# Two-layer graph and feed-forward kernel: graph stage in chunks of 256 rows, adjacency loaded as int32

## Chip, cores and metric

One Trainium2 chip, all 8 cores; each core takes 2 of the 16 graphs and the cores don't talk to one another. The metric is the device time in microseconds of the slowest core.

## What is computed

```python
def gnn(x, relation, weight, bias):          # x: layernorm of the input, (16, 512, 128)
    masks = (relation[None] == rel_ids[:, None, None, None]).astype(x.dtype)   # 4 relations
    h = jnp.einsum('rbnm,bmd->rbnd', masks, x)
    y = jnp.einsum('rbnd,rdo->bno', h, weight)
    return y + bias

def step(h, _):                              # 30 times
    h = h + 0.01 * jnp.tanh(h)
    h = h * jax.nn.sigmoid(h)
    h = _layernorm(h, ln_w, ln_b)
    h = jnp.einsum('bsc,dc->bsd', h, W) + b
    return (h, None)

x = x + gnn(_layernorm(x), adj, weight, bias)
x = x + scan(step, _layernorm(x), 30 steps)
```

The adjacency is int32, 16 x 512 x 512; its values are compared with 1 to 4.

## The kernel before

A core holds its two graphs (B = 2) in 4 row tiles of 128 each (T = 4). Two tiles make a chunk (TPC = 2), so there are four chunks (C = 4): 0 and 1 of graph 0, 2 and 3 of graph 1. Every engine runs a list of instructions in program order, and semaphores join them.

**Loads.** SyncE issues x of graph 0 in two halves, the identity, the ffn weights, the layernorm columns, the ffn bias, x of graph 1, the graph bias and the graph weights (L207 to L214). GpSimd issues the adjacency, two loads for a graph, and these cast int32 to bf16 on the way (`load_adj`, L230 to L233); the loads of graph 1 stand behind the first rstd operations in GpSimd's list.

**Graph stage.** VectorE takes the statistics of x (`stats_of_x`), GpSimd the power -1/2 (`graph_rstd1`), VectorE normalises and splits x into two float16 parts (`normalise_x`, L458 to L472) and compares the adjacency with each relation (`compare`, L474 to L480, 1024 values a partition in one instruction). TensorE sums the masks against both parts, for a whole graph of 512 rows at once (`sum_masks`, L311 to L324), into one PSUM bank a relation. ScalarE copies each sum out (`copy_h`, L397 to L401). TensorE multiplies by the relation's weights (`times_weights`, L326 to L337), first for chunks 0 and 1, then, after the sums of graph 1, for chunks 2 and 3. GpSimd has meanwhile added the graph bias to x (`add_gnn_bias`, L253 to L260) and split the ffn bias into three bf16 parts (`split_bias`, L262 to L275). VectorE adds x and takes the second statistics (`add_x`, L482 to L489), GpSimd the power (`graph_rstd2`), VectorE normalises (`normalise_h`, L491 to L499). The order is written out by hand for each engine.

**Scan.** Each of the 30 steps of a chunk is a chain over the engines: tanh (ScalarE, L414), u (VectorE, L540), silu (ScalarE, L419), statistics (VectorE, L444), the variance and its power (GpSimd, L286 and L290; for chunk 3 the variance on VectorE, L564), transposes (TensorE, L368), a copy (ScalarE, L424), the product (TensorE, L377), its scaling (VectorE, L553), the bias (TensorE, L386). The four chunks are interleaved by the table `ORDER` (L24 to L40): each engine repeats its row of the table, and an entry says how many steps behind the chunk is. `run_scan` (L189) walks it and leaves out what was issued ahead for step 0.

In the last step the scaling is followed at once by a wait for that chunk's bias and the final sum:

```python
                if step == N_ITERS - 1:

                    dve.wait_ge(s_h[c], N_ITERS)
                    nc.vector.tensor_tensor(chunk_of(x1, c), h_ps[c], chunk_of(x1, c), ALU.add)\
```

The banks: chunk results and transposes lie in eight different banks, the relation sums in banks 4 to 7. Ahead of the masks TensorE runs ten matmuls of zeros and ones to warm up (L340).

Of the kernel before, what the change touches and what calls it, by code (L numbers as in the profile page):

```python
# [7 lines left out]
F32 = mybir.dt.float32  # L8
F16 = mybir.dt.float16
# [31 lines left out]

VAR_ON_DVE = tuple(c for stage, c, _ in ORDER["dve"] if stage == "var")
# [5 lines left out]
def build(nc, x, adj_t, gnn_weight, gnn_bias, ln_columns, ffn_w, ffn_b, units, out):  # L48
# [16 lines left out]
    WARM_UP = 10  # L65

    with ExitStack() as ctx:
# [21 lines left out]
        adjT = sb("adjT", [P, B, T, N], BF16)  # L89
        masks = sb("masks", [P, B, R, T, N], F16)  # L90
# [3 lines left out]
        hT = sb("hT", [P, B, R, N])  # L94
# [8 lines left out]
        ident = sb("ident", [P, P])  # L103
# [4 lines left out]
        wT = sb("wT", [P, D])  # L108
        wT_scaled = sb("wT_scaled", [P, D])
        w2 = sb("w2", [P, D])  # L110
        ln_col = sb("ln_col", [P, 2])
        gnn_bias_rows = sb("gnn_bias_rows", [P, D])
# [4 lines left out]
        x_biased = sb("x_biased", [P, B, T, D])  # L117
# [5 lines left out]
        def bank(i, tiles):  # L123
            return psum[:, i, 0:tiles * D].rearrange("p (j d) -> p j d", d=D)
# [5 lines left out]
        warm_ps = bank(7, T)  # L130
        w2_ps = psum[:, 0, 0:D]
        wlnb_ps = psum[0:1, 1, 0:D]

        s_x = [sems(f"s_x{b}", HALVES) for b in range(B)]
        s_adj = [sems(f"s_adj{b}_", HALVES) for b in range(B)]
        s_w = sem("s_w")
        s_wg = sem("s_wg")
        s_ident = sem("s_ident")
# [8 lines left out]
        s_x_biased = sem("s_x_biased")  # L147
        s_gnn_bias = sem("s_gnn_bias")
# [7 lines left out]
        s_masks = sem("s_masks")  # L156
        s_h_sum = sem("s_h_sum")
        s_hT = sem("s_hT")
# [30 lines left out]
        def run_scan(engine, stages, first=()):  # L189


            for n in range(N_ITERS + MOST_STEPS_BEHIND):
                for name, c, behind in ORDER[engine]:
                    step = n - behind
                    if 0 <= step < N_ITERS and not (step == 0 and c < CPB and name in first):
                        stages[name](c, step)
# [4 lines left out]
        def _(sp):  # L201
            def load_x(b):
                for half in range(HALVES):
                    own = slice(half * HT, (half + 1) * HT)
# [24 lines left out]
        def _(pool):  # L229
# [49 lines left out]
            for b in range(B):  # L279
                add_gnn_bias(b)  # L280
# [323 lines left out]
```

## Time and profile before

| | |
|---|---|
| median of 3 runs | 183.03 us (182.62 to 183.34) |
| span of the profiled execution, slowest core (core 4) | 181.5 us |
| spans of the eight cores | 179.2 to 181.5 us |
| mean granted TensorE clock of core 4 | 0.969 |
| busy share of the span | TensorE 88%, VectorE 85%, ScalarE 69%, GpSimd 64% |

The profile gives of its own execution the span, from the first to the last instruction of a core; its time is counted beside the three runs, whose median stands 1.5 us above the span. TensorE is PE (its weight loads are PEld), VectorE DVE, ScalarE ACT, GpSimd POOL, SyncE SP; a q behind a name is that engine's queue for issuing. A busy share is a mean over a graph stage of some 36 us and a scan of some 140.

### The profile page before, as it was taken

To read this page: it belongs to the slowest core of one execution; us is meant where nothing else is said; L and a number is where in the kernel's file an instruction comes from. 1 tells how busy PE (TensorE), PEld (TensorE's weight loads), DVE (VectorE), ACT (ScalarE), POOL (GpSimd) and SP (SyncE) were. 2 spreads that over 40 slices of the span, in tenths; PEclk is the share of its full clock that TensorE was granted. 3 is DMA by queue.
4 is the path that set the end of the run, shared out by engine and by line. 5 is a ranking of instruction groups with operands and counts; after the bars stand their busy time and mean duration, and the time that the engine had idled before them with its cause. 6 is when DMAs were issued, how large, how long until landed. Compare 5 with 4: busy or idle time off the path is not lost.

```text
span 181.5 us, 3226 instructions; the slowest of 8 cores (179.2 to 181.5 us)
## 1 busy us (share of the span) xinstructions
PE 159.1 (88%) x982; PEld 113.1 (62%) x982; DVE 154.2 (85%) x462; ACT 124.6 (69%) x370; POOL 116.5 (64%) x234
## 2 busy tenths in 40 slices
PE   7259999969999999999999999999999999999961
PEld 2023674847776666766676666666777777776640
DVE  2189985387999999999999999999999999999973
ACT  3000416266888888888888888888888888888840
POOL 4404595134777777777777777777777777777741
PEclk9956999996999999999999999999999999999998
DMA  4891000000000000000000000000000000000012
GB/s 61 99 257 31 0 2 4 0 0 0 7 0 0 0 0 5 0 0 0 4 0 2 2 0 4 0 0 0 0 5 2 0 2 4 0 0 0 0 34 87
DMA packets 2564, 2.77 MB, mean 15 GB/s; under 512 B 497, under 2 KB 1906, under 8 KB 2546
## 3 DMA queue, kind: packets, MB, share of 16 engines
q0 software_dynamic: 576, 1.05, 4.6%
q1 hardware_dynamic: 1970, 1.51, 2.6%
q8 instruction: 8, 0.13, 0.3%
q14 instruction: 10, 0.08, 0.1%
HBM read 3.08 MB, written 0.52 MB: 20 GB/s over the span
## 4 chain that ended last, share of the span: by engine, by line
PE 65%; DVE 17%; ACT 7%; DMA 5%; issue 4%; POOL 0%; POOLq 0%
PE psum L377 25%; PE psum L368 14%; PE psum L386 12%; PE psum L320 9%; DVE psum L553 8%; DVE u L540 6%; ACT tanh_out L414 6%; DMA adjT<-adj_t 5%; PE psum L333 4%; DVE stats L444 1%; DVE x L558 1%; ACT v L419 0%; POOL rstd L250 0%; DVE h L497 0%; DVE xn L462 0%
## 5 line engine op out<-in xcount | busy, mean ns | idle before, releaser
L290 POOL TENSOR_TENSOR rstd<-var,minus_half 128x2 f32<-128x2 f32 x120 | 83.4, 703 | 8.3 <-DVE var L564 0.8
L377 PE MATMUL psum<-w,vT 128*128 128x128 f32 x480 | 82.0, 294 | 0.5 <-ACT vT L424 0.5
L377 PEld LDWEIGHTS psum<-w,vT 128*128 128x128 f32 x480 | 63.8, 193 | 5.3 <-ACT vT L424 0.9
L414 ACT ACTIVATE tanh_out<-psum 128x256 f32<-128x256 f32 x116 | 44.5, 383 | 19.8 <-PE psum L386 19.2
L553 DVE TENSOR_TENSOR psum<-psum,rstd 128x256 f32<-128x256 f32 x120 | 51.1, 426 | 4.4 <-PE psum L377 0.6
L368 PE MATMUL psum<-ident,v 128*128 128x128 f32 x240 | 50.2, 291 | 4.8 <-ACT v L419 1.1
L444 DVE BATCH_NORM_STATS2 stats<-v 128x6 f32<-128x256 f32 x120 | 50.9, 424 | 0.3
L540 DVE SCALAR_TENSOR_TENSOR u<-tanh_out,psum 128x256 f32<-128x256 f32 x116 | 47.5, 409 | 4.1 <-ACT tanh_out L414 0.4
L419 ACT ACTIVATE v<-u 128x256 f32<-128x256 f32 x120 | 49.5, 412 | 1.7 <-DVE u L540 1.7
L424 ACT ACTIVATE vT<-psum 128x256 f32<-128x256 f32 x120 | 44.7, 372 | 3.5 <-PE psum L368 3.4
L286 POOL TENSOR_SCALAR var<-stats 128x2 f32<-128x2 f32 x90 | 19.6, 218 | 34.1 <-DVE stats L444 34.1
L386 PE MATMUL psum<-bias,ones 128*128 128x256 bf16 x120 | 34.3, 286 | 7.7 <-DVE psum L553 3.7
L368 PEld LDWEIGHTS psum<-ident,v 128*128 128x128 f32 x240 | 26.0, 142 | 16.1 <-ACT v L419 15.7
L386 PEld LDWEIGHTS psum<-bias,ones 128*128 128x128 bf16 x120 | 11.6, 97 | 24.6 <-DVE psum L553 20.2
L400 ACT ACTIVATE hT<-psum 128x512 f32<-128x512 f32 x8 | 4.8, 598 | 19.3 <-PE psum L320 19.3
L320 PE MATMUL psum<-masks,x_hi 128*128 128x512 f16 x32 | 11.2, 436 | 5.3 <-DVE x_hi L467 5.3
L320 PE MATMUL psum<-masks,x_lo 128*128 128x512 f16 x32 | 10.9, 427 | 0.0
L244 POOL TENSOR_TENSOR rstd<-var,minus_half 128x2 f32<-128x2 f32 x4 | 2.8, 704 | 10.8 <-DVE var L449 10.8
L320 PEld LDWEIGHTS psum<-masks,x_hi 128*128 128x128 f16 x32 | 3.4, 109 | 10.2 <-DVE masks L479 6.4
L479 DVE TENSOR_SCALAR masks<-adjT 128x1024 f16<-128x1024 bf16 x16 | 5.7, 414 | 3.5 <-DMA adjT<-adj_t 3.5
L333 PEld LDWEIGHTS psum<-wg,hT 128*128 128x128 f32 x64 | 7.6, 192 | 0.5 <-issue 0.2
L333 PE MATMUL psum<-wg,hT 128*128 128x128 f32 x64 | 7.8, 278 | 0.0
(41 smaller groups left out, 52.1 us busy)
## 6 DMA issues: line engine op xcount, KB each, us to landing
adjT<-adj_t POOLq DMA_DIRECT2D x4, 256.0 KB, 8.5
x<-x SPq DMA_DIRECT2D x4, 128.0 KB, 5.1
out<-x SPq DMA_DIRECT2D x4, 128.0 KB, 1.9
wg<-gnn_weight SPq DMA_DIRECT2D x1, 256.0 KB, 7.7
ident<-units SPq DMA_DIRECT2D x1, 64.0 KB, 8.2
wT<-ffn_w SPq DMA_DIRECT2D x1, 64.0 KB
gnn_bias_rows<-gnn_bias SPq DMA_DIRECT2D x1, 64.0 KB, 5.5
bias<-part SPq DMA_DIRECT2D x3, 0.2 KB, 1.7
```

Source lines behind the costliest of these rows:

```text
L290: nc.gpsimd.tensor_tensor(rstd[:, c], var[:, c], minus_half[:, 0:TPC], ALU.pow)\
L320: last = nc.tensor.matmul(hT_ps[r], part_of_x[:, b, i, :], masks[:, b, r, i, :], start=(i == 0 and part_of_x is x_hi), stop=(i == T - 1 an ...
L333: last = nc.tensor.matmul(y_ps[c][:, t, :], hT[:, b, r, j * P:(j + 1) * P], wg[:, r, :], start=(r == 0 and t == 0), stop=(r == R - 1 and t ...
L368: last = nc.tensor.transpose(vT_ps[c][:, t, :], v[:, c, t, :], ident[:, :])
L377: last = nc.tensor.matmul(h_ps[c][:, t, :], vT[:, c, t, :], w2[:, :], start=(t == 0), stop=(t == TPC - 1))
L386: nc.tensor.matmul(h_ps[c], ones3[:, :], bias3[:, :].unsqueeze(1).broadcast_to([P, TPC, D]), start=False, stop=True, skip_group_check=True ...
L414: nc.scalar.activation(tanh_out[:, c], src, ACT.Tanh).then_inc(s_tanh[c], 1)
L419: nc.scalar.activation(v[:, c], u[:, c], ACT.Silu).then_inc(s_v[c], 1)
L424: nc.scalar.activation(vT[:, c], vT_ps[c], ACT.Identity).then_inc(s_vT[c], 1)
L444: return nc.vector.bn_stats(st.rearrange("p t s -> p (t s)"), src.rearrange("p t d -> p d t"))
L540: nc.vector.scalar_tensor_tensor(out=u[:, c], in0=tanh_out[:, c], scalar=TANH_SHARE, in1=h0[:, c] if step == 0 else h_ps[c], op0=ALU.mult, ...
L553: nc.vector.tensor_tensor(h_ps[c], h_ps[c], over_features(rstd[:, c]), ALU.mult)\
```

## The change

The graph stage is cut into chunks of 256 rows throughout: masks, sums, copies and weight products are made for one chunk at a time. TensorE's order is sums of 0, of 1, products of 0, sums of 2, products of 1, sums of 3, products of 2 and of 3. The adjacency is loaded as int32 by eight loads of 0.26 MB on the queues of SyncE and ScalarE, and ScalarE converts it to bf16. The constants come in two loads. The graph bias is a matmul of a row of ones into the bank of the products. Step 0 of chunks 0, 1 and 2 is issued ahead of `run_scan`. The final sum takes the place that u would have in a 31st step. A chunk's result and its transposes share one bank, and there are eight warm-up matmuls.

```diff
+FIRST_CHUNKS = 3
-    WARM_UP = 10
+    WARM_UP = 8
+    OWN = TPC * P
...
-        h_ps = [bank(4 * (c // CPB) + c % CPB, TPC) for c in range(C)]
-        vT_ps = [bank(4 * (c // CPB) + CPB + c % CPB, TPC) for c in range(C)]
-        hT_ps = [psum[:, 4 + r, :] for r in range(R)]
-        y_ps = [bank(2 + c, TPC) for c in range(C)]
+        h_ps = [tiles_of(c, 0) for c in range(C)]
+        vT_ps = [tiles_of(c, TPC) for c in range(C)]
+        y_ps = h_ps
+        hT_ps = [psum[:, C + r, 0:OWN] for r in range(R)]
...
@@ sync
+            load_x(0, 0)
+            load_x(0, 1)
+            load_adj(0, 1)
+            sp.dma_start(row_in[:, :], rows).then_inc(s_rows, 16)
+            load_adj(1, 1)
+            sp.dma_start(consts[:, :], columns).then_inc(s_consts, 16)
+            for half in range(HALVES):
+                load_x(1, half)
+            for c in range(CPB, C):
                 for half in range(HALVES):
+                    load_adj(c, half)
...
@@ gpsimd
-            graph_rstd1(0)
-            load_adj(1)
-            graph_rstd1(1)
             for b in range(B):
-                add_gnn_bias(b)
-            split_bias()
+                graph_rstd1(b)
...
+            graph_rstd2(0)
+            first_step(0)
+            graph_rstd2(1)
+            split_bias()
+            graph_rstd2(2)
+            first_step(1)
+            first_step(2)
+            graph_rstd2(3)
...
@@ tensor
+            def add_gnn_bias(c):
+                pe.wait_ge(s_rows, 16)
+                pe.wait_ge(s_ones_row, 1)
...
+                nc.tensor.matmul(y_ps[c], ones_row[:, :], row_in[:, D:2 * D].unsqueeze(1).broadcast_to([1, TPC, D]),
+                                 start=True, stop=False)
+            def sum_masks(c, r, halves):
+                b = c // CPB
+                for half in halves:
+                    if half == 0 and c >= 1:
+                        pe.wait_ge(s_hT[c - 1], r + 1)
...
+                            last = nc.tensor.matmul(hT_ps[r], part_of_x[:, b, i, :], masks[:, c, r, i, :],
...
             for c in range(CPB):
-                times_weights(c, 0)
-            sum_masks(0, 1, R - 1)
-            for c in range(CPB):
-                for r in range(1, R):
-                    times_weights(c, r)
+                add_gnn_bias(c)
             for half in range(HALVES):
                 for r in range(R):
-                    sum_masks(1, half, r)
-
-            pe.wait_ge(s_hT, R + CPB)
+                    sum_masks(0, r, [half])
+            for r in range(R):
+                sum_masks(1, r, range(HALVES))
+            prepare_w2()
+            add_gnn_bias(2)
+            pe.wait_ge(s_wg, 16)
+            for r in range(R):
+                times_weights(0, r)
+            for r in range(R):
+                sum_masks(2, r, range(HALVES))
+            add_gnn_bias(3)
+            for r in range(R):
+                times_weights(1, r)
+            for r in range(R):
+                sum_masks(3, r, range(HALVES))
             for c in range(CPB, C):
                 for r in range(R):
                     times_weights(c, r)
...
+            for c in range(FIRST_CHUNKS):
+                step_turn(c, 0)
+            for c in range(FIRST_CHUNKS):
+                step_product(c, 0)
...
@@ scalar
+            for c in range(CPB):
+                act.dma_start(adj_in[:, c, 0:HT], adj_t[:, c, 0:HT]).then_inc(s_adj[c][0], 16)
+            act.dma_start(wg[:, :, :], gnn_weight).then_inc(s_wg, 16)
...
+            def convert(c):
+                for half in range(HALVES):
+                    own = slice(half * HT, (half + 1) * HT)
+                    act.wait_ge(s_adj[c][half], 16)
+                    nc.scalar.activation(adjT[:, c, own], adj_in[:, c, own], ACT.Identity).then_inc(s_conv[c], 1)
...
+            convert(0)
+            convert(1)
+            for r in range(R):
+                copy_h(0, r)
+            convert(2)
+            convert(3)
             for r in range(R):
                 copy_h(1, r)
+            step_tanh(0, 0)
+            for r in range(R):
+                copy_h(2, r)
+            step_silu(0, 0)
+            for r in range(R):
+                copy_h(3, r)
+            step_tanh(1, 0)
+            step_silu(1, 0)
+            step_tanh(2, 0)
+            step_silu(2, 0)
+            for c in range(FIRST_CHUNKS):
+                step_copy(c, 0)
...
@@ vector
             compare(0, 0, range(1, R))
             normalise_x(0, 1)
             compare(0, 1, range(R))
+            compare_all(1)
             prepare_w()
             stats_of_x(1)
+            compare_all(2)
             for half in range(HALVES):
                 normalise_x(1, half)
             finish_w()
+            compare_all(3)
...
             def step_u(c, step):
+                if step == N_ITERS:
+                    dve.wait_ge(s_h[c], N_ITERS)
+                    nc.vector.tensor_tensor(chunk_of(x1, c), h_ps[c], chunk_of(x1, c), ALU.add)\
+                        .then_inc(s_sum[c], 1)
+                    return
...
+            add_x(0)
+            normalise_h(0)
+            step_u(0, 0)
+            add_x(1)
+            step_stats(0, 0)
+            normalise_h(1)
+            add_x(2)
+            step_u(1, 0)
+            normalise_h(2)
+            step_stats(1, 0)
+            step_u(2, 0)
+            step_stats(2, 0)
+            add_x(3)
+            normalise_h(3)
```

## Rows read from the trace of the kernel before

**Rows 1.** Chain of waits in order of time: start us, us, what

```profile
1.23 8.39 DMA adjT<-adj_t
...
11.05 8.97 PE psum L320 x28
...
25.25 6.91 PE psum L320 x32
32.16 3.58 PE psum L333 x32
```

**Rows 2.** Stretches of one microsecond: engines' busy time, PEclk granted, DMA share, GB/s

```profile
2.00:3.00 1.00, 1.00 (x3) 0.30 (x2) 0.00 (x0) 0.21 (x2) 0.66 (x2) 1.00 0.70 225
10.00:11.00 1.00, 0.00 (x0) 0.00 (x0) 0.93 (x5) 0.00 (x0) 0.00 (x0) 0.50 1.13 293
...
15.00:16.00 1.00, 1.00 (x4) 0.30 (x2) 0.96 (x6) 0.00 (x0) 0.03 (x1) 0.50 0.04 8
...
41.00:42.00 1.00, 1.00 (x6) 0.94 (x6) 0.69 (x2) 0.36 (x1) 0.92 (x3) 0.50 0.00 0
...
43.00:44.00 1.00, 1.00 (x7) 0.81 (x7) 0.79 (x3) 0.69 (x2) 0.00 (x0) 0.50 0.00 0
```

**Rows 3.** Timeline of the graph stage: start us, us, engine, line

```profile
1.33 4.45 PE L341 MATMUL psum<-ones 128*128 128x512 bf16 x10 [1.33 <-DVE ones L440]
...
5.55 0.43 DVE L444 BATCH_NORM_STATS2 st<-x 128x6 f32<-128x256 f32 x1 [1.72 <-DMA x<-x]
...
9.64 0.43 DVE L479 TENSOR_SCALAR masks<-adjT 128x1024 f16<-128x1024 bf16 x1 [3.45 <-DMA adjT<-adj_t]
...
17.32 2.55 POOL L258 TENSOR_TENSOR x_biased<-x,gnn_bias_rows 128x512 f32<-128x512 f32 x2
17.36 1.38 DVE L467 TENSOR_SCALAR x_hi<-xn 128x256 f16<-128x256 f32 x1
...
21.70 2.96 POOL L265 CAST part<-bias 1x128 bf16<-1x128 f32 x1 [1.84 <-DVE bias L512]
21.76 2.75 DVE L479 TENSOR_SCALAR masks<-adjT 128x1024 f16<-128x1024 bf16 x8
...
26.07 0.28 POOL L274 CAST part<-rest 1x128 bf16<-1x128 f32 x1
```

**Rows 4.** Timeline of VectorE in the last three waves of the scan

```profile
166.83 0.43 DVE L553 TENSOR_TENSOR psum<-psum,rstd 128x256 f32<-128x256 f32 x1
...
171.41 0.43 DVE L553 TENSOR_TENSOR psum<-psum,rstd 128x256 f32<-128x256 f32 x1
...
177.88 0.42 DVE L553 TENSOR_TENSOR psum<-psum,rstd 128x256 f32<-128x256 f32 x1
...
178.68 0.42 DVE L558 TENSOR_TENSOR x<-psum,x 128x256 f32<-128x256 f32 x1 [0.38 <-PE psum L386]
```

**Rows 5.** Costliest groups, ScalarE's copy of a relation sum: busy us, mean ns

```profile
L400 ACT ACTIVATE hT<-psum 128x512 f32<-128x512 f32 x8 | 4.8, 598 | 19.3 <-PE psum L320 19.3
```

**Rows 6.** Timeline of TensorE in the scan: a bias matmul and its successor

```profile
46.61 0.28 PE L386 MATMUL psum<-bias,ones 128*128 128x256 bf16 x1
...
46.73 0.38 PE L368 MATMUL psum<-ident,v 128*128 128x128 f32 x2
```

**Rows 7.** Timeline between the stages: chunks 2 and 3 enter the scan

```profile
35.77 0.42 DVE L487 TENSOR_TENSOR x<-psum,x_biased 128x256 f32<-128x256 f32 x1 [0.62 <-PE psum L333]
...
36.94 0.72 POOL L250 TENSOR_TENSOR rstd<-var,minus_half 128x2 f32<-128x2 f32 x1 [1.03 <-DVE var L449]
...
38.20 0.42 DVE L540 SCALAR_TENSOR_TENSOR u<-tanh_out,h 128x256 f32<-128x256 f32 x1
38.32 0.42 ACT L414 ACTIVATE tanh_out<-h 128x256 f32<-128x256 f32 x1 [0.51 <-DVE h L497]
...
38.66 0.42 ACT L419 ACTIVATE v<-u 128x256 f32<-128x256 f32 x1
...
39.21 0.42 DVE L444 BATCH_NORM_STATS2 stats<-v 128x6 f32<-128x256 f32 x1
```

More of the change, by code:

```diff
@@ L8 @@
 F32 = mybir.dt.float32
+I32 = mybir.dt.int32
 F16 = mybir.dt.float16
@@ L45, with build @@
 LAST_ORDER = (0, 1, 2, 3)
-def build(nc, x, adj_t, gnn_weight, gnn_bias, ln_columns, ffn_w, ffn_b, units, out):
+def build(nc, x, adj_t, gnn_weight, columns, rows, out):
     P, B, T, D = x.shape
@@ L189, in run_scan @@
         def run_scan(engine, stages, first=()):
-            for n in range(N_ITERS + MOST_STEPS_BEHIND):
+            for n in range(N_ITERS + 1 + MOST_STEPS_BEHIND):
                 for name, c, behind in ORDER[engine]:
                     step = n - behind
-                    if 0 <= step < N_ITERS and not (step == 0 and c < CPB and name in first):
+                    if 0 <= step < N_ITERS + (name == "u") and not (step == 0 and c < FIRST_CHUNKS and name in first):
                         stages[name](c, step)
@@ L308, in prepare_w2 @@
                 nc.tensor.matmul(w2_ps, centre[:, :], wT_scaled[:, :], start=True, stop=True)
-                nc.tensor.matmul(wlnb_ps, ln_col[:, 1:2], wT[:, :], start=True, stop=True).then_inc(s_prep_pe, 1)
-            def sum_masks(b, half, r):
-                if half == 0 and b >= 1:
-                    pe.wait_ge(s_hT, (b - 1) * R + r + 1)
-                pe.wait_ge(s_masks, (b * HALVES + half) * R + r + 1)
-                for part_of_x, written in ((x_hi, s_hi), (x_lo, s_lo)):
-                    pe.wait_ge(written, b * HALVES + half + 1)
-                    for i in range(half * HT, (half + 1) * HT):
-                        last = nc.tensor.matmul(hT_ps[r], part_of_x[:, b, i, :], masks[:, b, r, i, :],
-                                                start=(i == 0 and part_of_x is x_hi),
-                                                stop=(i == T - 1 and part_of_x is x_lo))
+                nc.tensor.matmul(wlnb_ps, ln_col[:, 1:2], wT, start=True, stop=True).then_inc(s_prep_pe, 1)
@@ new lines, in add_gnn_bias @@
+            def add_gnn_bias(c):
+                pe.wait_ge(s_rows, 16)
+                pe.wait_ge(s_ones_row, 1)
+                if c == C - 1:
+                    pe.wait_ge(s_bias, 1)
+                    pe.wait_ge(s_prep_dve, 2)
+                nc.tensor.matmul(y_ps[c], ones_row[:, :], row_in[:, D:2 * D].unsqueeze(1).broadcast_to([1, TPC, D]),
[5 more added lines that the diff above has]
+                        pe.wait_ge(s_hT[c - 1], r + 1)
+                    if c == 0:
+                        pe.wait_ge(s_masks[c], half * R + r + 1)
+                    elif half == 0:
+                        pe.wait_ge(s_masks[c], r + 1)
+                    for part_of_x, written in ((x_hi, s_hi), (x_lo, s_lo)):
+                        pe.wait_ge(written, b * HALVES + half + 1)
+                        for i in range(half * HT, (half + 1) * HT):
+                            last = nc.tensor.matmul(hT_ps[r], part_of_x[:, b, i, :], masks[:, c, r, i, :],
+                                                    start=(i == 0 and part_of_x is x_hi),
+                                                    stop=(i == T - 1 and part_of_x is x_lo))
```

174 lines of the change are left out of this document (63 added, 111 removed).

## The prediction, made blind

> **What bounds the kernel now.** I read the chain of waits in order of time first, because it says which work cannot move. The reader is to see three pieces ahead of the scan: the first adjacency load on the GpSimd queue (8.39 us), then TensorE from 11.05 us on with hardly a gap until the last weight products end at 35.74 (32.16 + 3.58) [rows 1]. So the graph stage waits for a load and then for TensorE. The work there is 64 mask matmuls of 512 columns, at 6.91 / 32 = 0.216 us once the clock is up, and 64 weight-product instructions at 3.58 / 32 = 0.112 us [rows 1]; the first 28 mask matmuls took 8.97 us instead of 28 x 0.216 = 6.05.
>
> The stretches of one microsecond explain those 2.9 us: after its idle time TensorE was granted 0.50, the 1.2 GHz level, still in 15 to 16 us, and it fell to 0.50 again from 41 to 44 us, where the scan begins. They also show the load rates: 225 GB/s at a 0.70 share of the DMA engines in 2 to 3 us, 293 GB/s in 10 to 11 us [rows 2].
>
> The timeline of the graph stage shows the warm-up matmuls from 1.33 to 5.78, the second half of x at 5.55, and the first mask at 9.64, held by the adjacency although x had long been there [rows 3]. From that mask to the first matmul is 1.41 us (9.64 to 11.05).
>
> The timeline between the stages shows how a chunk enters the scan, and the tail of the timeline how it leaves. The scan between is periodic: VectorE's last product scaling of a wave stands at 166.83 and 171.41, a period of 4.58 us [rows 4]. Its order and forms are not changed, so I carry 30 periods over at the same length. The two ends are what the change can move.
>
> **The start of TensorE.** The adjacency (2.1 MB as int32 for a core) now goes by the SP and ACT queues. With x 0.52, weights 0.26 and constants 0.13 it is 3.0 MB. I take 290 GB/s from 2.1 us on, shared evenly by the two queues, as no copy there is cast by the software queue any more. SP has 0.13 + 0.13 MB of x, then 0.26, 0.26 of adjacency; ACT has 0.26, 0.26 and the weights. So the second half of x and the first adjacency half land at 2.1 + 0.52/0.29 = 3.9, say 4.1 us, the next two at 5.9, the fourth at 7.7, constants and the second graph's x at 9.1, chunk 2 at 10.9, chunk 3 at 12.7. At 225 GB/s the first becomes 4.6 and the last 15.7; both are bounds. ScalarE converts 512 values a partition in 0.60 us, the row of its copy of 512 [rows 5], which gives 4.75. The first compare has 512 values; whole ones of 1024 take 2.75 / 8 = 0.34 us [rows 3], so it lies between 0.17 and 0.34, and 0.21 is taken. TensorE starts at 4.75 + 0.05 + 1.41 - 0.13 = **6.1 us instead of 11.05**. Statistics of x end at about 4.7 and don't hold it.
>
> **TensorE's order.** Each mask matmul now has 256 columns and there are 128. Nothing of 256 columns with 16-bit weights stands back to back in the trace. The nearest row is the bias matmul, 256 columns in bf16 at 46.61, with the next start at 46.73: 0.12 at most, 0.108 if half of 0.216 [rows 6]. I take 0.108, thus 3.45 us a chunk, the same total. Upper end: 0.16, if the load of the 128 weights shows behind every matmul (half a 512-column matmul more a quarter). Bias by TensorE: four matmuls of 256 columns in float32, each two instructions of twice 0.112, 0.45 us each; two lie ahead of the first masks. Weight products of a chunk: 16 x 0.112 = 1.8.
>
> The half clock costs 2.9 us before. The idle time behind the warm-up shrinks from 5.3 us (5.78 to 11.05) to about 1.2 (eight of ten matmuls end at 4.9) [rows 3], part of it filled by bias matmuls, so I keep half of it, 1.5, with 0 and 2.9 as ends. Then: chunk 0 sums 6.1 to 11.1; chunk 1 to 14.6; ffn weights and bias 0.9 to 15.5; products of 0 to 17.3; sums of 2 to 20.8; bias 21.25; products of 1 to 23.05; sums of 3 to 26.5; **products of 2 to 28.3; of 3 to 30.1**, where 35.74 stood.
>
> What hides the rest: ScalarE converts chunk 3 by 14.1 and copies the sums of chunk 1 by 15.4, while TensorE wants them at 17.3. These copies are queued behind the conversion, so a late last load would hold them. VectorE has both halves of the second graph's x split by 16.9. With no cold start TensorE would ask from 15.8 on, so that 1.1 of the 1.5 us would come back. The copies of chunk 2 stand behind the first tanh, and end one by one ahead of the sums that need the bank. The removed GpSimd additions (1.3 us each) were off the path.
>
> **GpSimd's place.** The bias split now stands between the second and third chunk's rstd. Its first cast took 2.96 us [rows 3]. It ran from 21.70 to 24.66, and VectorE's eight compares from 21.76 to 24.51; the last cast ended at 26.35, so the other four took 1.7. Likewise x_hi took 1.38 us beside GpSimd's 2.55 us of additions [rows 3]. I read both as one engine waiting for the other, and a cast alone as 0.28; the split then runs 26.3 to 28.3, with VectorE doing no compare, and hides ahead of 29.5. If the 2.96 belongs to the cast itself, the third rstd is 1.4 us late; this end is kept.
>
> The Trainium skill, "SBUF — State Buffer", section "SBUF: two separate sides", states that VectorE in its fast mode and GpSimd hold a shared port pair as an exclusive lock for a whole instruction. By that rule the split costs nothing here, by the other reading 1.4 us.
>
> **The entry ladder.** Here most of the gain is lost again. VectorE's written order puts chunk 2's whole first step ahead of chunk 3's x addition: it waits for 28.3, although chunk 3 follows at 30.1. From rows 7: addition to rstd start 1.17 (35.77 to 36.94), rstd 0.72, to the tanh 0.66 (37.66 to 38.32). So x of chunk 2 at 28.35, rstd 29.52 to 30.24, tanh 30.90; u 0.47 on, 31.37; silu 0.46 on, 31.83; statistics 0.55 on, 32.38; x of chunk 3 at 32.72; rstd 33.89 to 34.61 (GpSimd is just free of chunk 2's own); tanh of chunk 3 at **35.3, against 38.32** [rows 7]: 3.0 of TensorE's 5.6 us are left. The last chunk to enter sets the wave; the clock's fall in that stretch is carried over as it is.
>
> **The tail.** In the last step VectorE waits for each bias matmul behind its own scaling. The last scaling would stand at 171.41 + 4.58 = 175.99; it stands at 177.88, and the sum at 178.68 [rows 4]. With the sum moved to where u would stand, 1.9 us go. Between 1.4 (four stores closer together) and 2.2.
>
> **Sum.** -3.0 - 1.9 = -4.9: span 181.5 to 176.6. The 183.03 median is 1.5 above the span, and I keep that: **178.1 us**.
>
> **Rivals.**
> (B) TensorE warm at the start and between the stages: 1.1 more at the start and half of 41 to 44 us, 1.1 to 1.5, between the stages [rows 2]: about 175.7. For it: far less idle time at the start. Against: between 30.1 and 35.7 TensorE has only six transposes and products of three chunks to do.
> (C) The same path, with one term later: GpSimd's 1.4; or loads at 225 GB/s; or x's second half at 5.55 as now; or all 2.9 us of half clock: 179.5 to 181.5.
> (D) Slower: a weight load that shows behind every 256-column matmul. All 128 stand ahead of the ladder, so 0.16 adds 6.7: 184.8. It decides from 0.108 + 4.9 / 128 = 0.146 us on. Against it: the 0.12 of rows 6, and the full 0.216 of the 512-column ones that hides every load.
> (E) Slower by late adjacency: VectorE and ScalarE take it all in order, and the copies of chunk 1 wait for the last load. It would have to land at about 21 instead of 12.7 us, under 160 GB/s; both rates of rows 2 speak against it.
> (F) The change doesn't do what it says: the load isn't what TensorE waits for, and its start stays beyond 9 us. Then 181 to 182. Only x landing still later than 5.55 would do that.
>
> The Trainium skill, "TensorE: Matmul & The Clock Gate", section "HAM oscillation — how this bites in real kernels", warns that idle gaps between bursts of matmuls put the array back to half clock. It speaks against (B): a second cold stretch where one stands now changes nothing, and two would cost another 1.1 to 1.5 us of the time above.
>
> **Chances.** Forecast 0.50, B 0.13, C 0.22, D 0.05, E 0.03, F 0.07. The range from 175.6 to 181.3 takes in the forecast, B and nearly all of C. A difference of 0.5%, 0.9 us, is about what a measurement of this kernel can tell from none. Faster by more: forecast, B and most of C, 0.83; within: F and a rest of C, 0.09; slower: D and E, 0.08.
>
> **What would show it.** The first mask matmul near 6.1; 128 of them about 0.108 apart when warm; the end of the last weight products near 30; VectorE idle ahead of chunk 3's addition with GpSimd and ScalarE as releasers; chunk 3's first tanh near 35.3; a period of 4.58; and the last addition 0.8 behind the last scaling with no wait ahead of that. It is wrong if the period changes, if 256-column starts are 0.15 apart, or if TensorE waits for copies behind a conversion.

## The result, and the profile after

The changed kernel takes 187.16 us (median of 4, 185.43 to 187.99) against 183.19: ratio 1.0206, 95% interval 1.0172 to 1.024. Forecast were 178.1 us and a range of 175.6 to 181.3. The slowest core is core 5 with a span of 185.3 us; the others have 181.0 to 184.1.

The 3.8 us between the spans (181.5 on core 4 before, 185.3 on core 5 after) lie in two places. TensorE's first mask matmul stands at 13.27 us instead of 11.05; from there to the last weight products pass 26.3 us instead of 24.7, of which 1.24 are two of the bias matmuls that TensorE has taken over. From the last products to the last addition it is 143.5 us after and 143.4 before: what the new tail gives, the entry into the scan takes.

The chain of waits in order of time, core 5, up to the scan (start us, us, what); it answers to [rows 1]:

```profile
2.09 9.14 DMA row_in<-rows
11.27 2.07 PE psum L316 x4
13.34 9.91 PE psum L333 x64
...
24.41 1.98 PE psum L343 x16
26.39 3.49 PE psum L333 x32
29.88 0.62 PE psum L316 x2
...
35.98 1.80 PE psum L343 x16
37.80 0.44 DVE x L530
```

The head of the chain is no longer the adjacency but a load of 1 KB: the two bias rows, fourth in SyncE's queue. Two graph-bias matmuls (L316, each two instructions in the trace) stand ahead of the first masks, and behind its warm-up, which ends at 4.94, TensorE does nothing until these rows are there. The timeline of the same stretch shows the rest; it answers to [rows 3]:

```profile
4.52 0.43 DVE L482 BATCH_NORM_STATS2 st<-x 128x6 f32<-128x256 f32 x1 [3.23 <-DMA x<-x]
4.76 0.63 ACT L421 ACTIVATE adjT<-adj_in 128x512 bf16<-128x512 int32 x1 [1.14 <-DMA adj_in<-adj_t]
...
9.11 0.43 DVE L482 BATCH_NORM_STATS2 st<-x 128x6 f32<-128x256 f32 x1 [3.96 <-DMA x<-x]
...
10.48 0.29 DVE L505 TENSOR_SCALAR x_hi<-xn 128x256 f16<-128x256 f32 x1
...
11.27 2.07 PE L316 MATMUL psum<-row_in,ones_row 1*128 1x256 f32 x4 [6.33 <-DMA row_in<-rows]
11.32 1.67 ACT L421 ACTIVATE adjT<-adj_in 128x512 bf16<-128x512 int32 x3 [5.93 <-DMA adj_in<-adj_t]
...
13.27 0.60 PE L333 MATMUL psum<-masks,x_hi 128*128 128x256 f16 x2
```

The first half of the adjacency is there at 4.76 (forecast were 4.1, and 4.75 for the end of its conversion, which comes at 5.39). But VectorE takes the statistics of both halves of x first, and the second half lands at 9.11 (5.55 before, 4.1 forecast). x_hi is written at 10.8; the bias matmuls then hold TensorE to 13.27. The stretches of one microsecond give the reason in their last two columns, DMA share and GB/s (PEclk ahead of them); they answer to [rows 2]:

```profile
2.00:3.00 1.00, 1.00 (x3) 0.30 (x2) 0.00 (x0) 0.88 (x1) 0.00 (x0) 1.00 0.94 288
3.00:4.00 1.00, 1.00 (x4) 0.42 (x3) 0.00 (x0) 0.61 (x2) 0.00 (x0) 1.00 0.94 110
4.00:5.00 1.00, 0.94 (x3) 0.04 (x1) 0.45 (x2) 0.24 (x1) 0.00 (x0) 1.00 0.76 102
5.00:6.00 1.00, 0.00 (x0) 0.00 (x0) 0.15 (x1) 0.39 (x1) 0.69 (x1) 1.00 0.91 176
6.00:7.00 1.00, 0.00 (x0) 0.00 (x0) 0.00 (x0) 0.00 (x0) 0.00 (x0) 1.00 0.87 189
7.00:8.00 1.00, 0.00 (x0) 0.00 (x0) 0.00 (x0) 0.00 (x0) 0.00 (x0) 1.00 1.03 148
8.00:9.00 1.00, 0.00 (x0) 0.00 (x0) 0.00 (x0) 0.00 (x0) 0.00 (x0) 0.92 0.67 86
9.00:10.00 1.00, 0.00 (x0) 0.00 (x0) 0.86 (x4) 0.00 (x0) 0.18 (x1) 0.50 0.97 205
...
12.00:13.00 1.00, 1.00 (x4) 0.52 (x2) 0.93 (x4) 0.99 (x2) 0.00 (x0) 0.50 1.06 400
```

From 3 to 9 us the DMA engines are 0.67 to 1.03 busy and move 86 to 189 GB/s; three microseconds later they move 400. From 2 to 9 us that is 1.1 MB in all, about 157 GB/s. The kernel before has the same weak stretch, in rows of the same view of core 4 that the prediction did not use:

```profile
4.00:5.00 1.00, 1.00 (x4) 0.32 (x3) 0.00 (x0) 0.00 (x0) 0.70 (x1) 1.00 0.41 12
...
6.00:7.00 1.00, 0.00 (x0) 0.00 (x0) 0.17 (x1) 0.00 (x0) 0.73 (x2) 1.00 1.02 97
```

The rest of the stage: at full clock 32 mask matmuls of 256 columns in 3.49 us, 0.109 each; a bias matmul 0.62; a chunk's products 1.98. The clock is granted at 0.50 until 19 us, for 5.7 us of sums. From 13.27 to the end of the products of chunk 3 (39.56) pass 26.3 us, 24.0 were forecast. Where the chunks enter the scan, the timeline of core 5 answers to [rows 7]:

```profile
35.82 3.74 PE L343 MATMUL psum<-wg,hT 128*128 128x128 f32 x32
...
37.80 0.42 DVE L530 TENSOR_TENSOR x<-psum,x 128x256 f32<-128x256 f32 x1 [1.28 <-PE psum L343]
...
38.98 0.80 POOL L255 TENSOR_TENSOR rstd<-var,minus_half 128x2 f32<-128x2 f32 x1 [1.36 <-DVE var L487]
...
40.45 0.42 ACT L437 ACTIVATE tanh_out<-h 128x256 f32<-128x256 f32 x1 [0.78 <-DVE h L540]
...
42.16 0.41 DVE L530 TENSOR_TENSOR x<-psum,x 128x256 f32<-128x256 f32 x1
...
44.68 0.42 ACT L437 ACTIVATE tanh_out<-h 128x256 f32<-128x256 f32 x1 [1.99 <-DVE h L540]
...
45.47 0.38 ACT L437 ACTIVATE tanh_out<-psum 128x256 f32<-128x256 f32 x1 [0.38 <-PE psum L397]
```

The first row is the products of chunks 2 and 3, whose end is the end of TensorE's graph stage (39.56). The two rows of line L530 are the additions of chunks 2 and 3, the last row is chunk 0's second tanh. From 37.80 to chunk 3's tanh at 44.68 pass 6.88 us; forecast were 6.92. The tail, VectorE, answers to [rows 4]:

```profile
168.02 0.43 DVE L595 TENSOR_TENSOR psum<-psum,rstd 128x256 f32<-128x256 f32 x1
...
172.61 0.43 DVE L595 TENSOR_TENSOR psum<-psum,rstd 128x256 f32<-128x256 f32 x1
...
181.81 0.42 DVE L595 TENSOR_TENSOR psum<-psum,rstd 128x256 f32<-128x256 f32 x1
182.14 0.89 DVE L578 TENSOR_TENSOR x<-psum,x 128x256 f32<-128x256 f32 x2
```

The period is 4.59 us still. Two periods behind 172.61 the last scaling would stand at 181.79; it stands at 181.81, so the stalls of the last wave are gone.

### The profile page after: what moved, and what is told of

Same layout as the page of the kernel before. It is cut to its first block, busy times and chain, and to the rows that moved or that the text cites. A ratio compares the mean times of both kernels' runs of the same rounds, so it can differ in the third digit from the quotient of the medians.

```text
span 185.3 us, 3390 instructions; the slowest of 8 cores (181.0 to 185.3 us)
## 1 busy us (share of the span) xinstructions
PE 162.6 (88%) x1052; PEld 121.2 (65%) x1052; DVE 152.3 (82%) x467; ACT 130.1 (70%) x386; POOL 109.0 (59%) x228
## 4 chain that ended last, share of the span: by engine, by line
PE 63%; DVE 16%; ACT 7%; DMA 5%; issue 4%; POOL 3%; SPq 1%; DVEq 0%
PE psum L388 23%; PE psum L379 13%; PE psum L397 12%; PE psum L333 9%; DVE psum L595 8%; ACT tanh_out L437 6%; DVE u L582 6%; DMA row_in<-rows 5%; PE psum L343 3%; POOL rstd L282 2%; PE psum L316 2%; DVE stats L482 1%; POOL rstd L255 1%; POOL var L278 1%; DVE h L540 1%
## 5 line engine op out<-in xcount | busy, mean ns | idle before, releaser
L282 POOL TENSOR_TENSOR rstd<-var,minus_half 128x2 f32<-128x2 f32 x120 | 83.4, 703 | 10.6 <-DVE var L601 3.1
L379 PE MATMUL psum<-consts,v 128*128 128x128 f32 x240 | 50.3, 292 | 6.4 <-ACT v L442 2.4
L379 PEld LDWEIGHTS psum<-consts,v 128*128 128x128 f32 x240 | 25.9, 142 | 18.0 <-ACT v L442 17.7
L397 PEld LDWEIGHTS psum<-bias,ones 128*128 128x128 bf16 x120 | 11.6, 96 | 23.7 <-DVE psum L595 19.1
L333 PE MATMUL psum<-masks,x_hi 128*128 128x256 f16 x64 | 13.9, 304 | 0.0
L333 PE MATMUL psum<-masks,x_lo 128*128 128x256 f16 x64 | 13.8, 302 | 0.0
L426 ACT ACTIVATE hT<-psum 128x256 f32<-128x256 f32 x16 | 5.6, 382 | 9.5 <-PE psum L333 9.4
L249 POOL TENSOR_TENSOR rstd<-var,minus_half 128x2 f32<-128x2 f32 x4 | 2.7, 690 | 14.0 <-DVE var L487 14.0
L255 POOL TENSOR_TENSOR rstd<-var,minus_half 128x2 f32<-128x2 f32 x4 | 2.9, 716 | 11.9 <-DVE var L487 11.9
L482 DVE BATCH_NORM_STATS2 st<-x 128x6 f32<-128x256 f32 x8 | 3.4, 430 | 7.3 <-DMA x<-x 7.2
L421 ACT ACTIVATE adjT<-adj_in 128x512 bf16<-128x512 int32 x8 | 4.5, 620 | 7.1 <-DMA adj_in<-adj_t 7.1
L316 PE MATMUL psum<-row_in,ones_row 1*128 1x256 f32 x8 | 3.5, 546 | 6.3 <-DMA row_in<-rows 6.3
```

The costliest lines, as they stand in the source:

```text
L282: nc.gpsimd.tensor_tensor(rstd[:, c], var[:, c], minus_half[:, 0:TPC], ALU.pow)\
L333: last = nc.tensor.matmul(hT_ps[r], part_of_x[:, b, i, :], masks[:, c, r, i, :], start=(i == 0 and part_of_x is x_hi), stop=(i == T - 1 an ...
L379: last = nc.tensor.transpose(vT_ps[c][:, t, :], v[:, c, t, :], ident)
L397: nc.tensor.matmul(h_ps[c], ones3[:, :], bias3[:, :].unsqueeze(1).broadcast_to([P, TPC, D]), start=False, stop=True, skip_group_check=True ...
L482: return nc.vector.bn_stats(st.rearrange("p t s -> p (t s)"), src.rearrange("p t d -> p d t"))
```

## The experiments

All times are medians, with the ratio to the kernel before on the same chip and its 95% interval; the ratio is estimated from the executions of both kernels and need not be the quotient of two medians. Where two kernels were measured on different chips, the ratios are what compares them. "Products to end" is the time from the last weight products to the last addition of one core.

**1 and 2. The bias rows.** In the first the rows are loaded first; in the second the bias matmuls also stand behind the sums of chunk 1.

```diff
+            sp.dma_start(row_in[:, :], rows).then_inc(s_rows, 16)
             load_x(0, 0)
...
# second kernel, TensorE
-            for c in range(CPB):
-                add_gnn_bias(c)
...            # sums of chunks 0 and 1
             prepare_w2()
+            for c in range(CPB):
+                add_gnn_bias(c)
```

> Change: the 1 KB load of the two bias rows is issued first on SyncE's queue instead of fourth. Theory S (the start): in the changed kernel TensorE's first mask matmul stands at 13.27 us on core 5 because two graph-bias matmuls ahead of it wait for these rows until 11.27 and then take 2.0 us at the half clock. With the rows early the first mask matmul starts when x_hi is written, at about 10.9, and the time falls by 1.5 to 2.4 us, to about 185.2. Rival E (the entry ladder): what sets the end is VectorE's written order from chunk 2's addition on, whose 6.9 us hang on the products of chunk 2, so an earlier start is passed on in full as well; only if VectorE or ScalarE are late by themselves (conversion of the second half at 11.3) would the time stay within 0.5 us of 187.2.

> Change: as the one before, and the bias matmuls of chunks 0 and 1 stand behind the sums of chunk 1. Theory S: nothing is ahead of the masks now, so start at about 10.9 as before it, but two float32 matmuls of 0.6 us go onto the path at full clock: 0.5 to 1.2 us slower than the kernel with rows first alone. If the bias matmuls kept the clock up in the earlier place, this shows as a longer cold stretch here. Rival: if the DMA engines, not the queue order, are late, both kernels are alike within 0.5 us.

Measured: 185.83 us (1.0146, 1.0101 to 1.0192) and 185.29 (1.0123, 1.0096 to 1.0149). The rows are there at 4.9 us and the bias matmuls are done ahead of the masks; the first mask matmul follows x_hi, on the slowest core at 11.8. So theory S holds for the wait, but 1.3 us came back instead of 1.5 to 2.4, as x's second half landed at 9.9 to 10.1 on the slow cores. The intervals of the first kernel and of the changed one overlap; that the wait is gone is in the trace, the size of its worth is uncertain. The second kernel's interval is clear of the changed one, but not of the first's: it was expected slower and isn't shown to be. Its bias matmuls lie at 19 to 22 us, and products to end is 142.4 us on its slowest core where the first has 143.5 (mean of eight cores 142.7 and 143.0); why wasn't separated.

**3. Chunk 3 enters earlier.**

```diff
             step_stats(1, 0)
+            add_x(3)
             step_u(2, 0)
+            normalise_h(3)
             step_stats(2, 0)
-            add_x(3)
-            normalise_h(3)
```

ScalarE takes chunk 3's tanh ahead of the three copies, GpSimd its power ahead of chunk 2's variance.

> Change: only the order in which the chunks enter the scan: chunk 3's addition, power, normalisation and tanh are moved ahead of chunk 2's u, variance and copies. Theory E (the ladder costs 2.4 us between the last products at 39.6 and chunk 3's tanh at 44.68, where it was 2.6 us before the change and is 5.1 now): tanh of chunk 3 moves to about 43.3 and the time falls by 1.0 to 1.4 us, to about 186.0. Rival: chunk 3 is not what sets the wave and the time stays within 0.4 us.

Measured: 187.9 us (1.0262, 1.0218 to 1.0306), no gain. The tanh did come 1.4 us earlier behind the products (3.7 us instead of 5.1), but from it to the last addition pass 141.5 us on core 1 instead of 138.3 (same core of the changed kernel). The timeline of that core shows who takes it back:

```profile
43.13 0.42 ACT L438 ACTIVATE tanh_out<-h 128x256 f32<-128x256 f32 x1 [0.77 <-DVE h L542]
...
43.87 2.93 PE L389 MATMUL psum<-w,vT 128*128 128x128 f32 x12 [1.02 <-ACT vT L448]
45.13 0.43 DVE L597 TENSOR_TENSOR psum<-psum,rstd 128x256 f32<-128x256 f32 x1 [1.70 <-PE psum L389]
...
46.59 0.42 PE L398 MATMUL psum<-bias,ones 128*128 128x256 bf16 x1
47.05 0.38 ACT L438 ACTIVATE tanh_out<-psum 128x256 f32<-128x256 f32 x1 [2.68 <-PE psum L398]
...
47.92 0.42 ACT L443 ACTIVATE v<-u 128x256 f32<-128x256 f32 x1 [0.18 <-DVE u L584]
```

Chunk 3's silu (last row) stands behind chunk 0's second tanh, that waits for chunk 0's bias, and the bias stands behind the products of all three early chunks, which TensorE takes in one block of 2.93 us with no scan work between. The edit itself moved that block back: ScalarE now takes the three copies that the block waits for behind chunk 3's tanh, at 43.45, 4.1 us behind the last products, where the changed kernel has them at 2.1, and the block then meets the half clock (2.93 us instead of 2.17). From chunk 0's second tanh (47.05) to the last addition pass 137.6 us, and 137.6 in the changed kernel (from 45.47 on core 5). So the wave follows that tanh and not chunk 3's: it stands 7.7 us behind the last products here and 5.9 there.

**4. The new tail alone, on the kernel before.**

```diff
-                if step == N_ITERS - 1:                      # in step_scale
-                    dve.wait_ge(s_h[c], N_ITERS)
-                    nc.vector.tensor_tensor(chunk_of(x1, c), h_ps[c], chunk_of(x1, c), ALU.add)\
...
+                if step == N_ITERS:                          # in step_u, run_scan one wave longer
+                    dve.wait_ge(s_h[c], N_ITERS)
+                    nc.vector.tensor_tensor(chunk_of(x1, c), h_ps[c], chunk_of(x1, c), ALU.add)\
...
```

> Change: the kernel before with only the last sums moved to the place of u in a 31st step. Theory T (the tail is worth what the rows of before say): the last scaling at 176.0 instead of 177.9 and the time 1.9 us shorter, about 181.2, between 1.4 and 2.2. Rival: the stores of four chunks or the last chain bound the end and less than 0.7 us is gained.

Measured: 181.82 us (0.9927, 0.99 to 0.9955), 1.4 us shorter, the lower end of what was expected. Products to end: 142.0 instead of 143.4. The last scaling isn't quite on the period: on core 5 it stands at 175.87, 0.36 behind 170.93 + 4.58.

**5. The adjacency by GpSimd's queue again.**

```diff
+            def load_adj(c, half):
+                own = slice(half * HT, (half + 1) * HT)
+                pool.dma_start(adjT[:, c, own], adj_t[:, c, own]).then_inc(s_adj[c][half], 16)
...
+            for c in range(CPB):
+                for half in range(HALVES):
+                    load_adj(c, half)
```

> Change: the changed kernel with the adjacency loaded as before, by GpSimd's queue with the cast to bf16 on the way (eight loads, those of chunks 2 and 3 behind the first powers), and no conversion on ScalarE; the rest of the change stays. Theory L (the int32 loads on the two hardware queues make the second half of x and the rows late): the second half of x lands at 4 to 6 us as in the kernel before instead of 6.6 to 9.1, the rows with it, and the first mask matmul stands at 8 to 10 us on the slowest core instead of 13.3; the time falls by 2.5 to 4.5 us. Rival (all loads are slow between 3 and 9 us whatever queue issues them): x lands as late as after the change and the time stays within 1 us of 187.2.

Measured: 184.25 us (1.0073, 1.0042 to 1.0105), 2.9 us shorter, the interval clear of the changed kernel's: theory L, though the second half of x still lands at 5.1 to 6.9, a little later than expected. The first mask stands at 8.0 to 11.6 us; on the slow cores the adjacency is what it waits for again.

**6 and 7. What stands ahead in the queues.** Both have the rows first. One holds every load behind chunk 0's back; one puts all loads on SyncE's queue in the order of need.

```diff
# one: held back
+            sp.dma_start(row_in[:, :], rows).then_inc(s_rows, 16)
             load_x(0, 0)
             load_x(0, 1)
             load_adj(0, 1)
+            sp.wait_ge(s_x[0][1], 16)
+            sp.wait_ge(s_adj[0][1], 16)
             load_adj(1, 1)
# ScalarE issues adjacency (1, 0) and the weights behind convert(0)
...
# other: one queue
+            sp.dma_start(row_in[:, :], rows).then_inc(s_rows, 16)
             load_x(0, 0)
+            load_adj(0, 0)
             load_x(0, 1)
             load_adj(0, 1)
+            load_adj(1, 0)
             load_adj(1, 1)
+            sp.dma_start(wg[:, :, :], gnn_weight).then_inc(s_wg, 16)
```

> Change: rows first, and every load behind chunk 0's is issued only when x of graph 0 and chunk 0's adjacency have landed. 0.78 MB are then in flight where 3.0 MB were. Theory C (the first loads are late because they share the DMA engines with the ones behind them): x's second half and chunk 0's adjacency have landed by 5 to 6 us, the first mask matmul stands at 7 to 8.5. What is behind may come too late for chunk 1 or 2, so the time may fall by 1 to 4 us. Rival D (the rate itself is low, 60 to 290 GB/s, in the first 6 us of loading, whoever shares it): second half of x still later than 7 us on the slowest cores and the time no better than with rows first, 185.8.

> Change: rows first, and all loads on SyncE's queue in the order of their need: x first half, adjacency first half of chunk 0, x second half, its second half, then the rest. Theory Q (two hardware queues that take turns make the packets slow, or let loads that are not needed yet go ahead): 0.39 MB are ahead of x's second half instead of 0.13 MB and as much of the other queue; the rate between 3 and 8 us rises above 290 GB/s and the second half of x lands by 6 us. Rival D (low rate in the first 6 us whoever shares it): the rate stays at 60 to 290 GB/s, the second half of x lands at 7 to 10 us, and the time is 185 to 187.

Measured: 183.25 us (1.0035, 1.0003 to 1.0067) and 183.21 (0.9993, 0.9959 to 1.0028), each 2.6 us under rows first alone and clear of it. Held back, the second half of x lands at 6.0 to 6.9 on every core and the first mask stands at 8.0 to 8.7; in one queue 6.1 to 7.7 and 7.9 to 9.6. So sharing with loads that nobody needs yet made up a large part of the delay, as theories C and Q have it. Holding back has its own price: chunk 1's adjacency, issued behind the wait, lands at 14.18 us on core 1, the chain of waits runs through it, and from the first mask to the last products pass 27.1 us instead of 26.3. Both theories were too hopeful: the low rate stays. The held-back kernel, core 1, in the same view:

```profile
3.00:4.00 1.00, 1.00 (x4) 0.42 (x3) 0.00 (x0) 0.30 (x1) 0.00 (x0) 1.00 1.34 132
4.00:5.00 1.00, 1.00 (x4) 0.16 (x2) 0.10 (x1) 0.33 (x1) 0.00 (x0) 1.00 0.07 6
5.00:6.00 1.00, 1.00 (x3) 0.81 (x4) 0.49 (x2) 0.00 (x0) 0.32 (x1) 1.00 0.78 115
6.00:7.00 1.00, 0.94 (x3) 0.22 (x1) 0.08 (x1) 0.00 (x0) 0.37 (x1) 1.00 0.65 245
```

With only 0.78 MB to load, almost nothing is recorded from 4 to 5 us. Rival D is true as well, only not alone.

**8. Chunk 0's product out of the block.** On the second kernel: chunk 3 enters as in the third, and TensorE takes chunk 0's transposes and product around the products of chunk 2.

```diff
+            step_turn(0, 0)
+            for r in range(R):
+                times_weights(2, r)
+            step_product(0, 0)
+            for r in range(R):
+                times_weights(3, r)
```

> Change: rows first, bias matmuls behind the sums of chunk 1, chunk 3's entry moved ahead as in the entry experiment, and chunk 0's transposes, copy and product taken out of the block behind the last products: they stand around the products of chunk 2, and the products of chunks 1 and 2 follow their own transposes. Theory B (in the entry experiment chunk 3's tanh came 1.4 us earlier and was given back, because its silu stands behind tanh of chunk 0's second step, and that behind a block of three chunks' products at half clock): now the first bias no longer waits for the block, the time from chunk 3's tanh to the last addition falls from 141.5 to 138.5 us or less, and the whole is 1.5 to 4 us faster than with rows first and bias late, 185.3. Rival: the periodic order locks in at the same place again, and the time stays within 0.7 us of 185.3.

Measured: 186.98 us (1.0228, 1.0179 to 1.0278), 1.7 us slower than its base and clear of it. From chunk 3's tanh to the last addition pass 139.7 us, products to end is 143.0 in all, 142.4 in the base, and the last products end 0.9 us later behind the first mask (mean of the cores), for TensorE waits inside them. Theory B as put here fell: moving single pieces of an entry with three chunks ahead gains nothing.

**9. The old entry**, on the kernel of one queue.

```diff
-FIRST_CHUNKS = 3
+FIRST_CHUNKS = 2
...
# VectorE
             step_u(1, 0)
-            normalise_h(2)
             step_stats(1, 0)
-            step_u(2, 0)
-            step_stats(2, 0)
+            add_x(2)
             add_x(3)
+            normalise_h(2)
             normalise_h(3)
```

On TensorE and ScalarE the transposes, copies and products of step 0 that stood ahead of `run_scan` are taken out too, and `run_scan` issues them.

> Change: the kernel with one load queue and the rows first, but the chunks enter the scan as in the kernel before: step 0 of chunks 0 and 1 only is issued ahead, VectorE takes the additions of chunks 2 and 3 one behind the other, and transposes, copies and products of step 0 stand in the scan's own order. Theory E (three chunks ahead of the scan cost time): from the end of the last products to the last addition 142.0 us, as in the kernel before with the new tail, instead of 143.5; the time falls by 1.0 to 1.5 us, from 183.2 to about 182.0. Rival: the 1.5 us belong to TensorE's clock and not to the order, and the time stays within 0.5 us of 183.2.

Measured: 180.58 us (0.9861, 0.9815 to 0.9907), 2.6 us shorter than its base and clear of it, more than the 1.0 to 1.5 expected. Products to end is 141.5 us on the slowest core (base 143.5). The timeline of that core:

```profile
34.93 0.41 DVE L521 TENSOR_TENSOR x<-psum,x 128x256 f32<-128x256 f32 x1
...
36.12 0.42 DVE L521 TENSOR_TENSOR x<-psum,x 128x256 f32<-128x256 f32 x1
...
38.69 0.42 ACT L432 ACTIVATE tanh_out<-h 128x256 f32<-128x256 f32 x1 [0.51 <-DVE h L531]
...
39.73 0.39 ACT L432 ACTIVATE tanh_out<-psum 128x256 f32<-128x256 f32 x1
```

Chunk 3's addition stands 1.2 us behind chunk 2's, not 4.4, and no block of products is ahead of the scan. Chunk 0's second tanh (last row) stands 3.6 us behind the last products (36.09) instead of 5.9, and from it to the last addition pass 137.8 us, the same as in experiment 3 and the changed kernel within 0.3. The clock has a part that isn't separated: after the entry the slowest core is granted 0.50 for 3.4 us here and for 6.8 in the base. But cores of both kernels with no fall recorded there differ as much, 140.2 to 140.5 against 142.5 to 142.8 us from products to end, so most of it is the order.

**10. int32 alone**, on the kernel of experiment 4.

```diff
             load_x(0)
+            load_adj(0, 0)
+            load_adj(0, 1)
...
+                nc.scalar.activation(adjT[:, b, own], adj_in[:, b, own], ACT.Identity).then_inc(s_conv, 1)
```

> Change: the kernel before with the new tail, and of the rest of the change only the adjacency as int32 (four loads of 0.52 MB behind x on SyncE's queue, converted by ScalarE; 512-row sums, old order). It has 181.8 us to beat. Theory L (int32 on a hardware queue is no faster than the software queue's cast as long as all loads are queued at once, because what is ahead of the first mask is 0.79 MB here): first mask matmul at 8.5 to 10.5 us on all cores, where it was 8.8 to 11.3, and the time 0 to 1 us shorter. Rival: the low rate of the first 6 us hits twice as many bytes, the first mask comes later than 11.3 and the time is 1 us or more longer.

Measured: 181.7 us (0.992, 0.9896 to 0.9944), the same as its base, with the first mask at 9.5 to 11.8, later than expected. In this order and with this tail, int32 on a hardware queue neither gains nor loses measurably.

**11. Sixteen warm-up matmuls**, on the kernel of one queue.

```diff
-    WARM_UP = 8
+    WARM_UP = 16
```

> Change: the kernel with one load queue and rows first, with 16 warm-up matmuls instead of 8, so that TensorE works until the masks come. Theory K (part of what was lost is the half clock at which the first sums run): the granted clock stays at 1.00 on the cores that had 0.96 and the sums of chunk 0 and 1 take 1 to 2.5 us less; the time falls by 0.7 to 2 us, from 183.2. Rival: the warm-up only moves when the clock falls, or VectorE's masks bound the sums instead, and the time stays within 0.5 us.

Measured: 180.83 us (0.9897, 0.9844 to 0.995), 2.4 us shorter by the medians, 1.8 by the ratios, and the two intervals nearly touch. The stretches of the base (core 3) and of this kernel (core 0), PEclk third from the end:

```profile
11.00:12.00 1.00, 1.00 (x6) 0.73 (x5) 0.94 (x4) 0.97 (x2) 0.00 (x0) 0.50 1.01 350
12.00:13.00 1.00, 1.00 (x7) 0.67 (x6) 1.00 (x5) 0.17 (x1) 0.00 (x0) 0.50 1.08 403
```

```profile
11.00:12.00 1.00, 0.77 (x7) 0.70 (x8) 1.00 (x5) 0.72 (x2) 0.00 (x0) 1.00 1.05 378
12.00:13.00 1.00, 1.00 (x12) 0.89 (x10) 1.00 (x4) 0.90 (x3) 0.00 (x0) 1.00 1.08 413
```

The counts take in matmuls that reach into the microsecond; from 12 to 13 us ten mask matmuls start instead of five. From the first mask to the last products the eight cores take 24.0 us in the mean instead of 25.7. The longer warm-up isn't free: on core 1 x_hi is written at 7.56, but warm-up and bias matmuls hold TensorE until 8.84. Some cores' clock records begin late (core 2 of the changed kernel lists no fall, yet starts 3 to 5 mask matmuls a microsecond until 14 us and 9 after), so the pace of the matmuls is the better evidence.

**12. The three together**: one queue, old entry, 16 warm-up matmuls (the diffs of 7, 9 and 11).

> Change: one load queue in the order of need with the rows first, the old entry into the scan, and 16 warm-up matmuls, all three together on the changed kernel. If the three terms are separate parts of one path (loads, entry, clock), they add up: 187.2 - 1.3 (rows) - 2.6 (queue) - 2.6 (entry) - 2.4 (clock) = 178.3 us, 2.5% under the kernel before. Rival: entry and clock gain share the same idle time of TensorE, and only one of them comes: 180.0 to 180.8 us.

Measured: 179.63 us (0.9817, 0.9785 to 0.9849), 3.4 us under the kernel before and 7.5 under the changed one. The median lies between the sum (178.3) and the rival (180.0 to 180.8), and the interval, 179.1 to 180.3 us (the ratios times 183.06), leaves out the sum and reaches the rival's lower end. By the medians about 1.3 us of the single gains are missing; as each of them is uncertain by half a microsecond or more, whether they overlap is not shown. The interval is apart from that of the kernel before with the new tail (0.99 to 0.9955), but not from the old entry alone (0.9815 to 0.9907).

## Why the prediction was wrong

The sign is wrong, and the step that failed first is "**6.1 us instead of 11.05**", the start of TensorE. It measured 13.27. Of the 7.2 us, 4.8 are the loads: x_hi was written at 10.8, and without the bias matmuls TensorE would have started at about 10.9 (9.11 + 1.8). Two assumptions made it. First, 290 GB/s from 2.1 us on, with 225 as the lower bound: both taken from good stretches. The weak one of the same view, 12 to 97 GB/s, was passed over, and the only reason for a steady rate was that the software queue casts nothing any more. The held-back kernel has no load on the software queue and the same weakness. Second, that all 3.0 MB could be queued at once, with only the 0.52 MB of its own turn counted ahead of x's second half. An estimate from the rows: at the 157 GB/s measured, 0.52 MB would land at 5.4 us (2.1 + 0.52 / 0.157); it landed at 9.1, when 1.1 MB had been moved. So the low rate alone makes 1.3 of the 5.0 us, and the other loads' bytes the larger rest. Experiments 6 and 7, which hold the later loads back or put them last, bring 2.6 us.

The other 2.4 us are in the sentence "two lie ahead of the first masks". It gave the bias matmuls 0.45 us each, put them into idle time, and didn't name what they wait for. They wait for the fourth load of SyncE's queue, behind 0.52 MB, and run at half clock. Experiment 1 shows the wait removed; its worth was 1.3 us by the medians, with intervals that overlap.

From the first mask to the last products 2.3 us more passed than forecast. Half clock took 2.8 us where 1.5 was kept (5.7 us at half rate), the bias 0.62 for 0.45, the products 1.98 for 1.8. Experiment 11 shows the clock's part: on a kernel that starts earlier, 1.7 us between the first mask and the last products. Upper end and mechanism stood in the text (2.9 us), the value was mis-sized.

The entry ladder was right in its steps for this kernel: 6.88 us against 6.92. Its sentence "The last chunk to enter sets the wave" is wrong. Experiment 3 brought that chunk 1.4 us earlier for nothing. On the slowest cores of all kernels with the new tail the end follows chunk 0's second tanh by 136.6 to 138.3 us, and chunk 3's first tanh by 137.2 to 141.5. Chunk 0's second tanh waits for chunk 0's bias, which stands behind the block of products where three chunks are ahead of the scan. That the forecast of this part held all the same is luck: chunk 3's first tanh moved back by 2.5 us behind the last products (2.6 to 5.1), chunk 0's second tanh by 2.3 (3.6 to 5.9). With the old entry 2.6 us come back (experiment 9).

"The clock's fall in that stretch is carried over as it is" failed too: it was 0.50 from 41 to 44 us before, and is 0.50 from 43 to 49 us after. What that costs wasn't measured by itself.

The tail was right in mechanism: its last scaling is back on the period, and experiment 4 gives it 1.4 us alone, where 1.9 was taken and 1.4 was the lower end. The period stayed at 4.59. The 256-column matmul takes 0.109 us against 0.108, so rival D was rightly kept small.

The first cast of the bias split took 0.28 us with VectorE doing no compare, as taken; GpSimd's timeline of core 5:

```profile
35.65 0.28 POOL L261 CAST part<-bias 1x128 bf16<-1x128 f32 x1
```

The trace agrees with the rule of the Trainium skill, "SBUF — State Buffer", section "SBUF: two separate sides", on the shared port pair: 2.96 us beside the compares, 0.28 without.

TensorE's clock fell twice again, for the first sums and at the entry. The trace agrees with the warning of the Trainium skill, "TensorE: Matmul & The Clock Gate", section "HAM oscillation — how this bites in real kernels", that idle gaps put the array back to half clock: both falls follow idle stretches (4.9 to 11.3 us, and 0.17 us of work in each of 40 to 41 and 41 to 42), and filling the first with work removed it.

The range was too narrow because the lower bound of the rate was no bound, and because rival C took the delays one at a time. Rival F came nearest ("x landing still later than 5.55"), and got 0.07. It too counted no loss beyond "as now": a start later than before was in no case. E's mechanism (copies behind conversions) did not occur; TensorE never waited for a copy in the chain.

## What to carry to other kernels

In these runs a load's landing time was set by the bytes queued ahead of it and beside it: order loads by need, hold back or put last what isn't needed yet, and give the small load that a first instruction waits for the first place. Take the rate from the same stretch of time, not from the best one. Work issued ahead of a periodic schedule cost time here because a block of it stood in front of the first instruction that closes the loop: find the instruction from which the time to the end is the same in every variant, and judge the entry by that one. Moving work from an idle engine to the one that bounds a stage costs its full time there: the bias matmuls, 0.62 us each. Idle time of the matrix engine ahead of a dense stretch was worth filling with dummy matmuls, up to the arrival of the data and not beyond it.

## What the runs showed of the hardware

The loads were slow at first whichever queues issued them: 12 to 97 GB/s from 3 to 8 us in the kernel before (core 4), 86 to 189 from 3 to 9 us in the changed one (core 5, its slowest), 6 to 245 from 3 to 7 us with only 0.78 MB in flight (held back, core 1). Other cores of the changed kernel were less slow: core 2 moved 388 GB/s from 8 to 9 us. From 12 to 13 us the changed kernel and those with one queue moved 400 to 413 GB/s on the cores shown. Why isn't settled; no run here changed what is read first or by how many cores.

A float32 matmul of a row of ones against 256 columns, two instructions in the trace, takes 0.62 us when it stands alone at full clock, more than the 0.45 forecast. In a row they are cheaper: in experiment 2 six such instructions take 1.56 us from 21.84 on (core 4), and start 0.215 us apart behind the first, so 0.43 us a matmul. At half clock they start 0.43 apart (11.86 to 12.29 and 12.71 in the changed kernel), two matmuls in 2.07 us.
